# Pair stage of a graph and slice-attention kernel: logits of 63 slices in 504 columns, and GpSimd's two small operations on variances and norms as one

## The edit

The logits are laid out with the head as the fastest index (slice, head) instead of (head, slice). The last slice's column of each head is subtracted from that head's other 63, which a softmax doesn't notice, so that the last slice's logits are zero. The eight zero columns are not computed: they are written to PSUM once ahead of the loop, and the 12 matmuls of a pair write the other 504. DVE reads the logits from PSUM in steps of eight values where it read neighbours; what it writes to `e` is laid out as before. In the edge stage one subtraction on DVE is new, and one product writes in steps.

POOL's two small operations (variance plus epsilon on four values, the maximum of the squared norm and an epsilon on two) become one addition over six values. ACT takes the maximum in the form relu(norm - epsilon), in one new operation of two values a partition after the squares of a pair.

```diff
 part_scale (DVE, edge stage)
-    last = v.tensor_tensor(c_f[:, k, :].rearrange("p (h g) -> p h g", h=HEADS),
+    last = v.tensor_tensor(c_f[:, k, :].rearrange("p (g h) -> p h g", h=HEADS),
...
 part_split (DVE, edge stage)
+    then(v.tensor_tensor(c_f[:, :, 0:USED].rearrange("p k (g h) -> p k g h", h=HEADS),
+                         c_f[:, :, 0:USED].rearrange("p k (g h) -> p k g h", h=HEADS),
+                         c_f[:, :, USED:HG].unsqueeze(2).to_broadcast([P, KC, SLICES - 1, HEADS]),
+                         ALU.subtract))
...
 POOL, pair stage
+    pool.memset(least[:, 0:2, :], LN_EPS).then_inc(ones_y, 1)
+    pool.memset(least[:, 2, :], NORM_EPS * NORM_EPS).then_inc(ones_y, 1)
+    pool.memset(minus_least[:, :], -NORM_EPS * NORM_EPS).then_inc(ones_y, 1)
...
+        if inside(s - 2, PAIRS):
+            pool.wait_ge(norm2_ready, s - 1)
         gate(pool)
-        pool.tensor_scalar(squares[:, r2, 0:4].rearrange("p (a t) -> p a t", a=2), mv[:, r2, :, :, 1],
-                           LN_EPS, 1.0, ALU.add, ALU.mult).then_inc(var_ready, 1)
-    if inside(s - 2, PAIRS):
-        pool.wait_ge(norm2_ready, s - 1)
-        gate(pool)
-        pool.tensor_scalar(squares[:, r2, 4:6], norm2[:, r2, :], NORM_EPS * NORM_EPS, 1.0, ALU.max,
-                           ALU.mult).then_inc(norm2c_ready, 1)
+        pool.tensor_tensor(squares[:, r2, :].rearrange("p (a t) -> p a t", a=3), mv[:, r2, :, :, 1],
+                           least[:, :, :], ALU.add).then_inc(var_ready, 1)
...
 DVE, pair stage
-    v.reduce_max(top[:, :], heads(banks[BL // 2].rearrange("p t n -> p (t n)")),
+    v.reduce_max(top[:, :].rearrange("p (t h) -> p t h", t=2),
+                 banks[BL // 2].rearrange("p t (g h) -> p t h g", h=HEADS),
                  AX).then_inc(top_ready, 1)
...
-    v.tensor_tensor(heads(e[:, r2, :]), heads(banks[BL // 2].rearrange("p t n -> p (t n)")),
-                    top[:, :].unsqueeze(2).to_broadcast([P, 2 * HEADS, SLICES]),
+    v.tensor_tensor(e[:, r2, :].rearrange("p (t h g) -> p t h g", t=2, h=HEADS),
+                    banks[BL // 2].rearrange("p t (g h) -> p t h g", h=HEADS),
+                    top[:, :].rearrange("p (t h) -> p t h", t=2).unsqueeze(3).to_broadcast(
+                        [P, 2, HEADS, SLICES]),
                     ALU.subtract).then_inc(shifted, 1)
...
 ACT, pair stage
-        last.then_inc(norm2_ready, 1)
+        last.then_inc(norm2_summed, 1)
     w_out(1)
+    n, r2, r4, gslot, t0 = at_pair(turn, j, 1)
+    if inside(n, PAIRS):
+        at_least(act, var_ready, n + 1)
+        act.wait_ge(norm2_summed, n + 1)
+        act.activation(mv[:, r2, 2, :, 1], norm2[:, r2, :], ACT.Relu,
+                       bias=minus_least[:, :]).then_inc(norm2_ready, 1)
...
 PE, pair stage
+    for t in range(2):
+        pe.matmul(bank[BL + t][:, :], zero_bf[:, 0:P], zero_bf[:, :], start=True, stop=True)
...
-    pe.matmul(bank[BL + t][:, :], yTH[:, r2, at], CL[:, k, :], start=(k == 0), stop=False)
-    pe.matmul(bank[BL + t][:, :], yTL[:, r2, at], CH[:, k, :], start=False, stop=False)
-    last = pe.matmul(bank[BL + t][:, :], yTH[:, r2, at], CH[:, k, :], start=False,
+    to = bank[BL + t][:, 0:USED]
+    pe.matmul(to, yTH[:, r2, at], CL[:, k, 0:USED], start=(k == 0), stop=False)
+    pe.matmul(to, yTL[:, r2, at], CH[:, k, 0:USED], start=False, stop=False)
+    last = pe.matmul(to, yTH[:, r2, at], CH[:, k, 0:USED], start=False,
                      stop=(k == KC - 1))
```

More of the change, by code:

```diff
@@ L19 @@
 HG = HEADS * SLICES
+USED = HG - HEADS
 KC = D // P
@@ L155, in early_tiles @@
             bn = sb("bn", [P, 2, 2, 2, 6], stack=stage)
-            mv = sb("mv", [P, 2, 2, 2, 2], stack=stage)
+            mv = sb("mv", [P, 2, 3, 2, 2], stack=stage)
             squares = sb("squares", [P, 2, 6], stack=stage)
@@ L749, in pair_stage @@
             norm2 = sb("norm2", [P, 2, 2], stack=stage)
+            least = sb("least", [P, 3, 2], stack=stage)
+            minus_least = sb("minus_least", [P, 1], stack=stage)
             unit = sb("unit", [P, 2, 2 * D], stack=stage)
@@ L772, in pair_stage @@
             norm2_ready = sem("norm2_ready")
-            norm2c_ready = sem("norm2c_ready")
+            norm2_summed = sem("norm2_summed")
             pow_ready = sem("pow_ready")
@@ L847, in on_gpsimd @@
                 pool.memset(zero_bf[:, :], 0.0).then_inc(ones_y, 1)
-                pool.wait_ge(ones_y, 6)
+                pool.memset(least[:, 0:2, :], LN_EPS).then_inc(ones_y, 1)
+                pool.memset(least[:, 2, :], NORM_EPS * NORM_EPS).then_inc(ones_y, 1)
+                pool.memset(minus_least[:, :], -NORM_EPS * NORM_EPS).then_inc(ones_y, 1)
+                pool.wait_ge(ones_y, 9)
                 def step(turn, j):
@@ L875, in step @@
                         at_least(pool, y_ready, s - 7)
-                        if inside(s - 2, PAIRS):
-                            pool.wait_ge(norm2c_ready, s - 1)
                         pool.wait_ge(var_ready, s + 1)
@@ L1045, in step @@
                         act.activation(relu[:, r4, :], z[:, r2, :], ACT.Relu).then_inc(relu_ready, 1)
-                        at_least(act, norm2c_ready, n - 1)
                         at_least(act, norm2_ready, n)
@@ L1051, in step @@
                                                   ACT.Square, accum_out=norm2[:, r2, t:t + 1])
-                        last.then_inc(norm2_ready, 1)
+                        last.then_inc(norm2_summed, 1)
                     w_out(1)
+                    n, r2, r4, gslot, t0 = at_pair(turn, j, 1)
[4 more added lines that the diff above has]
+                                       bias=minus_least[:, :]).then_inc(norm2_ready, 1)
                 run_steps(act, PAIRS, LAG, U, 2, step)
             def on_tensor(pe):
-                pe.wait_ge(ones_y, 6)
+                pe.wait_ge(ones_y, 9)
                 pe.wait_ge(c_read, 1)
```

## What the kernel has to compute

```python
# x: 50000 x 256, 12500 edges; 8 heads of width 64, 64 slices
n1 = layernorm(x)
neigh_mean = segment_sum(n1[src], dst) / max(deg, 1)
out = relu(concat([n1, neigh_mean]) @ W + b)
x = x + out / max(norm(out), 1e-12)                       # graph layer

y = layernorm(x)
x_mid, fx_mid = y @ W_x + b_x, y @ W_fx + b_fx            # 8 heads x 64
w = softmax((x_mid @ W_slice + b_slice) / temp, over the 64 slices of a head)
token = sum over nodes(fx_mid * w) / (sum over nodes(w) + 1e-5)
out_slice = softmax(q k^T * scale) v                      # among the 64 tokens of a head
x = x + (out_slice weighted by w) @ W_out + b_out
```

## Baseline

| what | before |
|---|---|
| median of 3 runs (lowest to highest) | 2599.8 us (2599.28 to 2601.7) |
| profiled execution: own time, span of the trace | 2599.06 us, 2596.6 us |
| busy share of the span: PE, DVE, ACT, POOL | 96%, 90%, 71%, 72% |
| share of PE in the chain that ended last | 85% |
| busy in 1000 to 1800 us of the span (800 us, inside the pair stage): PE | 800.00 us |
| the same: DVE, ACT, POOL | 763.41, 713.86, 777.71 us |
| granted TensorE clock in that stretch | 1.00 |
| the same stretch, idle of ACT before `wT` (it waits for PE) and before `wH` (it waits for POOL) | 47.0, 29.1 us |

### Profiler output for the unedited kernel

The page is one execution under the profiler, slowest core; times in us unless marked ns, Lnnn a source line. Parts: engine busy times, 40 slices in busy tenths (PEclk is TensorE's granted clock), DMA queues, the critical chain, the costliest instruction groups (busy, mean ns, idle before and its releaser), DMA issues.

```text
span 2596.6 us, 54159 instructions
## 1 busy us (share of the span) xinstructions
PE 2503.6 (96%) x14434; PEld 2143.9 (83%) x14435; DVE 2334.7 (90%) x4740; ACT 1838.4 (71%) x3546; POOL 1874.1 (72%) x1612
## 2 busy tenths in 40 slices
PE   7877699999999999999999999999999899999999
PEld 5666588888888888888888888888887688888888
DVE  6877799999999999999999999999997688888888
ACT  3444588888888888888888888888887333333332
POOL 6777699999999999999999999999999000000000
PEclk9999899999999999999999999999999799999999
DMA  8996243443434344343434434333332799999996
GB/s 309 353 358 209 99 157 145 153 154 142 157 145 154 144 151 156 140 159 145 152 146 151 156 139 160 145 151 148 149 139 98 268 379 379 374 379 376 378 377 262
DMA packets 152447, 541.28 MB, mean 208 GB/s; under 512 B 18710, under 2 KB 20104, under 8 KB 152398
## 3 DMA queue, kind: packets, MB, share of 16 engines
q1 hardware_dynamic: 141480, 515.50, 52.3%
q0 software_dynamic: 9504, 24.39, 3.0%
q10 hardware_dynamic: 1414, 0.83, 0.1%
HBM read 272.53 MB, written 269.70 MB: 209 GB/s over the span
## 4 chain that ended last, share of the span: by engine, by line
PE 85%; DVE 1%; POOL 1%; issue 1%; ACT 0%; POOLq 0%; DVEq 0%; ACTq 0%
PE banks L1286 14%; PE banks L1287 7%; PE banks L1092 7%; PE banks L1096 7%; PE banks L1094 7%; PE banks L1076 7%; PE banks L1074 7%; PE banks L1075 7%; PE banks L1108 6%; PE banks L1147 3%; PE banks L1148 3%; PE banks L1149 3%; PE banks L1119 3%; PE banks L1131 3%; POOL w L900 0%
## 5 line engine op out<-in xcount | busy, mean ns | idle before, releaser
L1286 PE MATMUL banks<-MLH,wTH 128*128 128x512 f32 x1568 | 545.2, 392 | 3.2 <-DVE MLH L1339 3.2
L885 POOL TENSOR_TENSOR wL<-w,wH 128x1024 fp32r<-128x1024 f32 x196 | 472.0, 2408 | 2.8 <-ACT wH L1022 2.7
L1287 PE MATMUL banks<-MLH,wTL 128*128 128x256 f32 x1568 | 439.0, 280 | 0.0
L1365 ACT ACTIVATE wTH<-wTg 128x2048 fp32r<-128x2048 f32 x98 | 188.1, 1919 | 351.2 <-PE banks L1287 351.2
L900 POOL TENSOR_TENSOR w<-e,erec 128x1024 f32<-128x1024 f32 x196 | 374.5, 1911 | 0.3 <-DVE erec L980 0.3
L1286 PEld LDWEIGHTS banks<-MLH,wTH 128*128 128x128 f32 x1568 | 295.1, 188 | 68.8 <-ACT MLH L1384 3.5
L1092 PE MATMUL banks<-wL,yH 128*128 128x512 f32 (+1 forms) x784 | 328.1, 418 | 1.4 <-POOL wL L885 1.4
L1074 PE MATMUL banks<-CL,yTH 128*128 128x512 f32 x784 | 325.1, 415 | 3.7 <-DVE yTL L985 3.6
L1096 PE MATMUL banks<-wH,yH 128*128 128x512 f32 (+1 forms) x784 | 311.0, 397 | 0.0
L1094 PE MATMUL banks<-wH,yL 128*128 128x512 f32 (+1 forms) x784 | 309.9, 395 | 0.0
L1076 PE MATMUL banks<-CH,yTH 128*128 128x512 f32 x784 | 309.4, 395 | 0.0
(11 more groups left out here) (202 smaller groups left out, 6694.0 us busy)
## 6 DMA issues: line engine op xcount, KB each, us to landing
wT_s<-wT SPq DMA_DIRECT2D x196, 512.0 KB, 3.1
wTg<-wT_s SPq DMA_DIRECT2D x98, 1024.0 KB, 7.2
nbr<-fill SPq DMA_DIRECT2D x98, 512.0 KB
ns<-nbr SPq DMA_DIRECT2D x98, 512.0 KB, 4.9
x_s<-x SPq DMA_DIRECT2D x98, 512.0 KB, 2.7
x1g<-x_s SPq DMA_DIRECT2D x98, 512.0 KB, 8.9
xs<-in_x SPq DMA_DIRECT2D x97, 512.0 KB, 3.8
out_x<-res SPq DMA_DIRECT2D x97, 512.0 KB, 5.9
```

Of the source, the lines that this page charges most:

```text
L885: pool.tensor_tensor(wL[:, r2, :], w[:, r2, :], wH[:, r2, :].bitcast(F32), ALU.subtract).then_inc(wL_ready, 1)
L1286: pe.matmul(to[:, :], wTH[:, r, at], MLH[:, k, :], start=(k == 0), stop=False)
L1287: last = pe.matmul(to[:, D:2 * D], wTL[:, r, at], MLH[:, k, D:2 * D], start=False, stop=(k == HC - 1))
```

## Timing with the edit

The kernel needs nearly the same time, 0.22% less.

| what | before | after |
|---|---|---|
| median of 11 runs each (lowest to highest) | 2600.63 us (2599.28 to 2607.39) | 2594.99 us (2589.79 to 2599.78) |
| ratio after to before, 95% interval | | 0.9978 (0.9969 to 0.9987) |
| profiled execution: own time, span | 2599.06, 2596.6 us | 2599.78, 2597.9 us |

The kernel became faster by 0.22%, 5.7 us of 2600.63, with an interval of 3.4 to 8.1 us. The execution that was profiled after the change is the slowest of its eleven, so its span says nothing of the gain; its steps and its stages can still be read one by one.

What follows compares the result with a forecast made beforehand. PE's matmuls were taken to bound the pair stage: 8.6 us gained from fewer columns, with 0.3 us counted for work that comes once, 8.3 us faster in all, giving 2591.5 us, range 2587 to 2606.

Steps and rivals of the forecast that it cites:

- PE alone sets the pace of the pair stage: Pair stage: PE's gapless matmuls set the 8.74 us step; POOL, 777.71 of 800 us busy, gives no time by its relief alone.
- 8 of 512 columns are 3.6 ns of a matmul, 44 ns of a step, 8.6 us in all: Pair stage: 12 matmuls a pair lose 8 of 512 columns, 44 ns a step, 8.6 us over 196 steps, the whole gain counted.
- The work in the edge stage and the zeroing come once: Edge stage and two zeroing matmuls: added work paid once, about 2 us at most, much of it off the path.
- The way to the slower side: Pair stage: DVE's two stepped PSUM reads, if half as long again, add 0.3 us a step, near 2658 us; slower: chance 0.23.
- ACT's new operation: Pair stage: two values, some 0.2 us a step, finds room because ACT waits 0.83 us a step for PE and POOL.

## Looking back

### Why the prediction came out right, and which of its steps did not

The forecast was 2591.5 us, 8.3 us faster, within 2587 to 2606; measured were 2594.99 us and a gain of 5.7 us (3.4 to 8.1). The main cause of the gain is a shorter step of the pair stage, 8.693 us for 8.744, and it took both halves of the change, because PE and POOL stood at the same pace.

- **PE alone sets the pace of the pair stage, so the columns are the whole gain, and POOL's relief alone gives no time.** This step failed in its first part. With the 504 columns alone the kernel took 2601.74 us against 2600.57 (ratio 1.0007, 0.9998 to 1.0016) and the step stayed at 8.737 us, since POOL needed that long. With POOL's one operation alone it took 2599.65 us (ratio 0.9998, 0.9989 to 1.0007) and a step of 8.754 us, since PE needed that long. Only together they gave 0.9978. The prediction had POOL's fullness before it, 777.71 of 800 us with only short gaps, and took it for a neighbour of the limit instead of the second limit. That PE was busy for 800 of 800 us was no proof: it showed the same 800 with the 504 columns alone, where POOL set the step. (The Trainium skill, "Perfetto Trace Analysis", Identifying the Most-Contended Engine, says that the matmuls' busy share is not a good measure of how close a kernel is to its roofline. The traces agree in so far as the share was the same under either limit.) The sign lay in the waits: in the kernel before, ACT waited in each of 92 steps for PE (47.0 us) and for POOL (29.1 us). Where one of the two set the step, ACT waited for that one alone: 68.1 us for POOL with the columns alone, 71.8 us for PE with POOL's operation alone.

- **8 of 512 columns are 3.6 ns of a matmul, 44 ns of a step, 8.6 us in all.** The mechanism held and the size nearly: 51 ns of a settled step, which would be 9.9 us over 195 steps; in the traces the pair stage became 7.1 us shorter, and 7.8 with the edge stage's work put back. Cut to 480 columns with POOL relieved, the step went to 8.579 us, 0.46 ns a column over the whole distance from 512, the price that had been assumed. It is an average: from 512 to 504 columns, with POOL relieved in both, the step fell by 0.061 us, 0.64 ns a column.

- **The work in the edge stage and the zeroing come once, about 2 us at most, much of it off the path.** This term failed. DVE's part of it lengthened two chunks of the edge stage from 6.38 to 8.34 us, and with that work put back to what it was they took 6.38 us again. With one copy at that place done sixteen times, 10.9 us more, the stage became 11.4 us longer and the kernel 7.6 to 15.6 us slower, so work there is not hidden; for an amount as small as 2 us the traces don't resolve the stage's end. The two zeroing matmuls took 0.86 us more, right ahead of the first pair's turn (275.57 to 276.43 us), where the granted clock was 0.50. By the settled step the sum is 9.9 - 2.0 - 0.9 = 7.0 us, by the traces' 7.1 us of the pair stage it is 4.2. Both lie inside the measured interval, and the prediction had counted 0.3 of the 2.9. That its time came out near owes something to luck: the step gained more than forecast, and the start took that back.

- **The way to the slower side, DVE's reads of PSUM in steps of eight values,** did not happen: 1214 and 1213 ns for 1215 and 1215. The Trainium skill, "Advanced Engine Details and Errata", PSUM Cachelines, tells of slower matmuls for patterns that leave neighbours apart; for these reads of DVE the measurement shows no cost at all. The cost came where it was not looked for, in the write: the same step of eight values into SBUF took 1084 ns a product for 686, and 686 again with that write put back to neighbouring places. The Trainium skill, on the same page, SBUF Cachelines, says that SBUF's lines hold 16 bytes and that an access to another line each time pays; eight fp32 values are 32 bytes, and the trace agrees for that write.

- **ACT's new operation** took 282 ns, where some 200 had been estimated, and cost nothing: ACT still waits 66.9 us in 92 steps for PE.

What stays open: the first 16 pairs took 118.0 us in the changed kernel's profiled execution and 112.7 in that of before. In the first, TensorE was granted the lower level (1.2 GHz) for 34.1 us between about 265 and 335 us, in the second for 20.5. That execution was the slowest of eleven, and the same 16 pairs took 113.3 to 114.6 us in the traces of the other runs, one of them with all of the change in the pair stage, so no cost of the change is read from it. In 290 to 500 us POOL's first operation of a step waited 10 times for DVE's variances in the changed kernel, 15.0 us, and 5 times, 8.4 us, in the kernel before; with POOL's operation alone it was 7 times, 11.0 us. What this costs was not tried.

### What to carry to other kernels

Where two engines need the same time for a step, relieving one shows nothing until the other is relieved as well: before pricing a change, look for a third engine that waits for both of them in every step, and don't take a full busy share of PE for proof that PE alone is the limit. Work that comes once can weigh against a small gain: here some 2.9 us of it stood against a gain of about 6, and 10.9 us more work in the start-up stage made it 11.4 us longer. If a layout must be in steps, here the read from PSUM was the free side and the write to SBUF the dear one.

### What the runs showed of the hardware that was not expected

The matmuls of the graph layer became a little slower where POOL was relieved. The kernel before and the kernel after, 1000 to 1800 us, groups by line:

```profile
L1148 PE MATMUL banks<-W1H,xTL 128*128 128x256 f32 x365 | 102.1, 280 | 0.0
L1149 PE MATMUL banks<-W1H,xTH 128*128 128x256 f32 x365 | 101.6, 278 | 0.0
```

```profile
L1165 PE MATMUL banks<-W1H,xTH 128*128 128x256 f32 x368 | 103.8, 282 | 0.0
L1164 PE MATMUL banks<-W1H,xTL 128*128 128x256 f32 x368 | 103.8, 282 | 0.0
```

By the starts of the first of these twelve matmuls and of the logits behind them, the group takes 1.51 us in the three kernels with POOL's one operation (504, 512 and 480 columns) and 1.49 us in the two without. That is 0.02 us of every step given back, enough to account for the step of 8.754 us, and not 8.744, with POOL's operation alone. The logit matmuls of 504 columns differ in the same way between two kernels: they come every 227 ns in the changed kernel and every 230 with the columns alone. Why matmuls of one form take different times in these kernels was not tried.
